# Eleven extra TensorE products on constants, placed in the gaps of the load phase and of the last chain

### What is the reference?

```
h = groupnorm(x, 32 groups)                       # 8 channels a group, over H and W
f = relu(conv_w @ h + conv_b)                     # 256 -> 64 channels
g = relu(conv_w @ mean_hw(h) + conv_b)            # 16 images x 64
gk, gk2 = relu(mix of g and its batch mean)       # 5x5 and dilated 3x3 taps, per image and channel
y = concat(depthwise(f, gk) + adap_bias, depthwise(f, gk2, dilation 2) + atrous_bias)
x = x + fuse_w @ y + fuse_b                       # 128 -> 256 channels
h = groupnorm(x, 32 groups)
x = x + halo_attention(h)                         # 8x8 blocks, windows of 16x16
```

### What does the change do?

`idle_products(bank, count)` multiplies the first 512 columns of the constants by `gmat`, float32, into a bank that holds nothing at that moment; nobody reads the result. Eleven such products are issued: 5 ahead of `groups(0)`, 3 ahead of `shifts(0)`, 1 ahead of `shifts(1)`, 1 ahead of `shifts(2)` behind a wait for the variance of batch 2, and 1 on each side of `group_product(4)`.

```diff
+            def idle_products(bank, count):
+                for _ in range(count):
+                    pe.matmul(bank, gmat, cst[:, 0:HALF], start=True, stop=True)
+
             def groups(k):
...
+            idle_products(pt12[:, 0:HALF], 5)
             groups(0)
+            idle_products(pt12[:, 0:HALF], 3)
             shifts(0)
             f_pair(0)
             f_pair(1, (0,))
             groups(1)
             f_pair(1, (1,))
+            idle_products(pt12[:, 0:HALF], 1)
             shifts(1)
             f_pair(2)
             f_pair(3, (0,))
             groups(2)
             f_pair(3, (1,))
+            pe.wait_ge(s_var, 3)
+            idle_products(px[:, :], 1)
             shifts(2)
             f_pair(4)
             groups(3)
...
             attention(3)
+            idle_products(phalf, 1)
             group_product(4)
+            idle_products(phalf, 1)
             attention(4)
```

### What does the profiler show before the change?

The page is one execution under the profiler, slowest core; times in us unless marked ns, Lnnn a source line. Parts: engine busy times, 40 slices in busy tenths (PEclk is TensorE's granted clock), DMA queues, the critical chain, the costliest instruction groups (busy, mean ns, idle before and its releaser), DMA issues.

```text
span 182.1 us, 5814 instructions
## 1 busy us (share of the span) xinstructions
PE 141.9 (78%) x2400; PEld 76.1 (42%) x2400; DVE 142.5 (78%) x276; ACT 108.6 (60%) x219; POOL 92.9 (51%) x139
## 2 busy tenths in 40 slices
PE   0000199599668999999999999999998889999340
PEld 0000133232334256545555556566574356563330
DVE  0088891994874657979989969999999989999830
ACT  2478394999861355756755927745774475355620
POOL 8900730822314397052252819953999724489460
PEclk9999999979999699999999999999999999999955
DMA  5999999999999987984496434999799999799986
GB/s 168 410 411 409 409 409 407 410 408 400 282 212 333 226 152 247 263 222 137 122 289 192 126 122 176 331 383 318 306 354 378 381 401 405 281 355 348 348 314 230
DMA packets 25050, 54.97 MB, mean 302 GB/s; under 512 B 2112, under 2 KB 15168, under 8 KB 23488
## 3 DMA queue, kind: packets, MB, share of 16 engines
q1 hardware_dynamic: 24608, 54.14, 87.2%
q10 hardware_dynamic: 416, 0.46, 0.9%
HBM read 32.80 MB, written 21.79 MB: 300 GB/s over the span
## 4 chain that ended last, share of the span: by engine, by line
PE 54%; DVE 12%; DMA 9%; POOL 8%; issue 6%; SPq 6%; ACT 2%; DVEq 0%; ACTq 0%; POOLq 0%
PE pf L850 23%; PE pt L834 13%; PE pf L761 7%; DVE sm L546 6%; PE pt L812 5%; DMA cw<-cw_t_dram 4%; DMA fc<-fd 4%; SPq L228 3%; SPq L233 2%; PE px L875 2%; POOL sm L297 2%; POOL xs L187 2%; POOL fc L316 1%; PE pf L785 1%; POOL cw L363 1%
## 5 line engine op out<-in xcount | busy, mean ns | idle before, releaser
L850 PE MATMUL pf<-reg,cst 128*128 128x512 f32 x128 | 59.4, 606 | 0.1
L479 ACT ACTIVATE junks<-xs,sm 128x1024 bf16<-128x1024 f32 x31 | 35.6, 1148 | 23.0 <-DVE xs L680 22.8
L680 DVE SCALAR_TENSOR_TENSOR xs<-pf,cst,xs 128x1024 f32<-128x1024 f32 x31 | 38.5, 1267 | 3.3 <-PE pf L850 3.0
L418 ACT ACTIVATE wa<-xs 128x1024 bf16<-128x1024 f32 x28 | 29.3, 1053 | 10.0 <-DMA xs<-x_dram 10.0
L850 PEld LDWEIGHTS pf<-reg,cst 128*128 128x128 f32 x128 | 22.9, 189 | 28.1 <-issue 27.9
L329 POOL TENSOR_TENSOR pre<-cst,sv 128x512 f32<-128x512 f32 x15 | 15.9, 1057 | 20.7 <-ACT reg L456 9.6
L187 POOL TENSOR_TENSOR xs<-xs,sm 128x128 f32<-128x128 f32 x58 | 21.4, 401 | 9.1 <-ACT sm L463 9.0
L297 POOL TENSOR_TENSOR sm<-sm 128x8 f32<-128x8 f32 x4 | 6.6, 1640 | 32.5 <-DVE sm L571 32.5
L761 PE MATMUL pf<-xs,junkt 128*64 128x512 f32 x80 | 23.1, 720 | 0.0
L665 DVE STREAM_TRANSPOSE reg<-pt 128x1024 f32<-128x1024 f32 x16 | 19.9, 1244 | 3.8 <-PE pt L834 3.8
L546 DVE BATCH_NORM_STATS2 sm<-xs 128x6 f32<-128x512 f32 x36 | 22.5, 681 | 0.2
(11 more groups left out here) (104 smaller groups left out, 151.8 us busy)
## 6 DMA issues: line engine op xcount, KB each, us to landing
xs<-x_dram SPq DMA_DIRECT2D x16, 1024.0 KB, 18.8
fc<-fd SPq DMA_DIRECT2D x48, 306.0 KB, 5.1
out_dram<-xs SPq DMA_DIRECT2D x8, 1024.0 KB, 6.5
out_dram<-xs SPq DMA_DIRECT2D x16, 256.0 KB, 4.9
out_dram<-xs SPq DMA_DIRECT2D x8, 512.0 KB, 4.0
fd<-own SPq DMA_DIRECT2D x20, 153.0 KB, 5.4
fd<-reg SPq DMA_DIRECT2D x12, 153.0 KB, 8.2
cst<-columns_dram ACTq DMA_DIRECT2D x1, 319.0 KB, 4.5
```

Source lines behind the costliest of these rows:

```text
L418: act.activation(junkl[m % 2], plane(n, c), func, scale=scale, accum_out=dst).then_inc(s_xs, 1)
L479: act.activation(junk[m % 2], plane(n, c), ACT.Square, bias=nwb[:, c:c + 1], accum_out=accq[:, 1, m:m + 1]).then_inc(s_sq, 1)
L680: dve.scalar_tensor_tensor(out=plane(n, c), in0=pf[c][:, :], scalar=fb[:, c:c + 1], in1=plane(n, c), op0=ALU.add, op1=ALU.add, accum_out=r ...
L850: mm = pe.matmul(pf[c][:, h * HALF:(h + 1) * HALF], fw[:, 128 * c:128 * (c + 1)], y2[n % 2][:, h * HALF:(h + 1) * HALF], start=True, stop= ...
```

### How long did it take before?

| | before |
|---|---|
| time, median of 3 | 184.57 us (184.36 to 185.49) |
| profiled execution | 183.96 us, span 182.1 us |
| TensorE busy | 141.9 us (78%) |
| VectorE busy | 142.5 us (78%) |
| ScalarE busy | 108.6 us (60%) |
| GpSimd busy | 92.9 us (51%) |
| chain that ended last | TensorE 54%, VectorE 12%, DMA 9%, GpSimd 8% |

### Faster or slower?

Slower: a run takes 3.0% more time than it did.

| | before | changed |
|---|---|---|
| time, median of 6 | 184.61 us (183.80 to 187.32) | 189.13 us (186.88 to 191.02) |
| profiled execution | 183.96 us, span 182.1 | 189.54 us, span 187.6 |
| TensorE busy | 141.9 us (78%) | 153.1 us (82%) |
| VectorE busy | 142.5 us | 142.0 us |

The ratio is 1.0299, with a 95% interval of 1.02 to 1.0398. Ratios leave disturbed executions out, so they differ a little from those of the medians, which take in all. The text ahead of the prediction says eleven products; the code issues twelve, ten in the load phase and two at the end.

The account below looks back on a forecast made before the run. The order of small steps, with TensorE's queue among them, was taken to bound the load phase and the chain behind the last image. 184.57 - 0.8 (load phase) - 0.8 (slow stretch) - 0.9 (end) = 182.1 us, range 180.2 to 183.9.

Parts of the forecast that it names:

- The products stand in gaps of TensorE, so they cost nothing: Whole change: no work removed; added products, about 0.92 us each at full clock, all stand in gaps, eight between 9.5 and 22 us.
- A raised clock ends batch 0 by 2.7 us sooner and the stretch at 36 us by 1.4: Load phase: if the products raise the clock, 1x1 convolution records speed up, batch 0 by 2.7 us, those from 36.23 by 1.4.
- up to 4: Load phase: up to 4 us of the gain reach the variance of batch 2, which had waited 2.17 us for TensorE.
- 0.8 us gets past the last image and ScalarE's stores: End of load phase: stores run until 52.97, so at most 2 us pass; a lower clock behind the wait leaves 0.8.
- the strongest way to no gain: TensorE idles from 48 to 51 us, the clock falls, attention matrix and half-pair take twice their 1.9 us: 184.2 us.
- The slow stretch from 59.43, at half a chance, 0.8: Eight convolution records from 59.43, 3.57 us against 1.94 at full clock: worth 1.6, no product near, half a chance, 0.8.
- The end, 0.9 us by a warm last attention product: Chain behind the last image: the last attention product takes 1.88 us at clock 0.50, the one before 0.95; gain 0.9.
- The range and the chances: Whole kernel: 180.2 to 183.9 us; faster by over 1% 0.63, within 1% 0.33, slower by over 1% 0.04.

### Why was the prediction wrong?

The forecast was 182.1 us; the kernel took 189.13. The main cause is that the ten extra products of the load phase, four instructions each, move all that follows in TensorE's instruction stream by 40 places. TensorE's instructions come in by transfer, in blocks of 256. In the changed kernel four block boundaries fall where the next block lands too late, and TensorE stands still until it is in: 4.6 us in four stalls inside the taps products, against 1.2 in two before. The longest stall, 2.17 us, stands where a block is used up in 3.0 us that lasted 7.6 before, and 4.6 of the loop's 6.3 us are lost around it and behind it. Two kernels show the cause. With all twelve products and 216 more tiny instructions at the head, which with the 40 make a whole block, the kernel took 184.82 us beside 184.47 for the kernel before on the same chip (ratio 1.0051, against 1.0299 without the 216), and its loop, from the first taps product to the end, 117.2 us. The products were all there, and the loss was gone; 256 tiny instructions at the head and no product changed nothing (ratio 1.0029). With 40 already met waits at the head and no product at all, four stalls came back, 3.5 us, the last of them ahead of the same four records, and the loop took 123.7 us where it takes 118.2; the times of that kernel show less by themselves (ratio 1.0157, interval 1.001 to 1.0303). No shift of the loop other than by 40 and by a whole block was tried.

- **The products stand in gaps of TensorE, so they cost nothing.** The step that failed. They did stand in gaps as to TensorE's time: the first ten records ran from 9.21 to 16.66 us, ahead of a group product at 17.50. But the sum counted time alone and had no term for the stream. Its size here is about 6.3 us: the loop took 124.5 us with the products against 118.2 before, and 117.2 with the products and the boundaries put back.
- **A raised clock ends batch 0 by 2.7 us sooner and the stretch at 36 us by 1.4.** As sizes these came about: 8.17 us became 5.37, and 5.07 became 3.65, and the variance of batch 2 started 4.4 us sooner, where "up to 4" was said. But only a part is owed to the products. In the three other traces without them the 24 records took 6.72 to 7.28 us and the 16 took 3.65: the slow 16 records were a fall of the clock in the one profiled execution of the kernel before. With 40 waits at the head and no product, batch 2's convolution reached the same point at 47.94 us, beside 51.28 before and 47.03 in the changed kernel.
- **0.8 us gets past the last image and ScalarE's stores.** The mechanism was right, its size was off. The stores ended 0.9 us sooner (52.07 against 52.97), but TensorE had idled 2.34 us for them, the clock was at 0.50 then, and the attention matrix took 3.75 us against 1.97. The half-pair behind it started at 55.17, against 55.01: nothing was left. This had been named as the strongest way to no gain, and that part of it came about. That the idle time brought the fall is not shown: with 256 tiny instructions at the head and no product, the attention matrix took 3.52 us behind 0.45 us of idle time.
- **The slow stretch from 59.43, at half a chance, 0.8.** In the profiled execution it was gone (1.94 us against 3.57), so the first taps product came 0.8 us sooner, where the two terms together said 1.6. In the kernel with the products and the 216 tiny instructions the stretch was slow again (3.48 us), and the first taps came 1.9 us later than before the change. The load phase's part was thus -0.8 us in one execution and +1.9 in another, 0.8 of which stood already at the first group product; with 40 waits and no product it was -2.9, at a clock of 1.00 from 30 to 62 us. No gain of the load phase by the products is shown.
- **The end, 0.9 us by a warm last attention product.** Missed in the changed kernel: it took 1.87 us at a clock of 0.50, as before. In the kernel with the boundaries put back by tiny products it took 1.06 us, and with 216 instructions of waits in their place 1.22, while the four traces without the products have 1.87 or 1.88. So the two products at the end can work, for up to 0.8 us, and did so in two traces of three.
- **The range and the chances.** 180.2 to 183.9 did not hold 189.13, and "slower by over 1%" had 0.04. The profile before had the warning: 1.2 us of "issue" in the middle of taps products, both ahead of instructions 256 apart in TensorE's stream. The prediction did not ask what they were.

What the sum for the changed kernel comes to, by the profiled executions: load phase -0.8, stalls +3.4, less 0.8 for a crossing of the kernel before that lies inside a busy group (eight records took 2.71 us in place of 1.94), the clock of 0.50 behind the stall of 2.17 us +1.7, waits for copies +1.5, which is +5.0 against a measured 187.6 - 182.1 = 5.5. That the stall brought the low clock was not tried by itself either; behind a stall of 1.66 us at the same place, with 40 waits and no product, the clock stayed full. That the longer waits for copies follow from the stalls was not tried by itself; in the kernel with the boundaries put back by tiny products they were 1.9 us, between 1.0 and 2.5.

### What carries over to other kernels?

In a kernel whose TensorE stream is thousands of instructions long, a few instructions added anywhere ahead of the main loop move the loop against the blocks in which instructions are fetched, and that can cost more than the edit is about; number the stream, look for "issue" waits that stand a whole block apart, and time the edit once more with the stream padded to a full block at a place where the engine has no work. Pad with tiny products rather than with waits: 256 instructions of the one took 3.3 us of the queue here, of the other 27. A kernel that was timed at one alignment has that alignment as a part of its tuning: compare two versions only at the same one.

Extra products that hold the clock up help only if they reach the place that is on the path: with those of the load phase three batches came forward by about 4 us, and TensorE then idled for 2.3 us ahead of the work that counted, where none was placed. Whether one placed there would have held the clock up was not tried. And a stretch that is slow in one profiled execution need not be slow in the next, so look at more than one before you count on mending it.

### What did the runs show of the hardware?

- TensorE's instructions came as 16 KB packets on a queue of their own, one for every 256 instructions. TensorE went on 1.3 to 1.8 us after its packet had landed, at every stall at a block boundary in the seven traces.
- From the crossing of one boundary to the start of the packet for the next it was 0.5 to 2.4 us in most blocks at 70 to 115 us of the kernel before and the changed one, and 2.5 to 4.7 us from 130 to 160 us, where the transfer engines' share was 0.94. That the packet waits there for other transfers fits this, but no run took the stores away, and one block speaks against it as the only reason: in the changed kernel the packet came 4.4 us after the crossing at 96.49, though the engines' share was 0.02 until 98.5.
- So the length of a block alone does not tell whether it stalls: at 96 us of the changed kernel one of 3.1 us passed without a stall, and at 162 us one of 3.0 us cost 2.17 us. In the kernel with 256 instructions of waits one that lasted 5.9 us, wanted at 137.02, cost 1.76.
- An already met wait instruction took 106 ns of TensorE's queue; a one-column float32 product took 3.34 us / 64 = 52 ns for its four instructions, even ahead of the first real work.
- The page's clock digits showed 9 for the first 29 us of the kernel before, although the convolution records ran slowly until then (24 records in 8.17 us, at the pace of 16 in 3.65 later 5.5). Durations told the clock there, and the digits did not.
- The clock's falls are not always in the same place of the same work: the stretch of the last half-pair took 3.57 us before, 1.94 in the changed kernel and 3.48 in the one with 216 tiny instructions more; 16 records of batch 1 took 5.07 us before and 3.65 with 40 waits at the head. The Trainium skill, "TensorE: Matmul & The Clock Gate", section "What's actually happening", says that one and the same kernel shows different numbers of slow products from run to run. These traces fit that, with the load phase unchanged in the three padded kernels that have no added 512-column product, but none of them is a second trace of the same kernel.
